# Zero products behind the last 21 units of a two-layer graph network kernel

**Trace summary.** One profiled execution on the slowest core, in us unless ns is written; L12 is line 12 of the kernel. 1 busy time (PEld: TensorE's weight loads), 2 busy tenths in 40 slices (PEclk: granted clock), 3 DMA queues, 4 the chain that ended last, 5 costly groups with the idle time before them and its releaser, 6 DMA issues.

```text
span 2064.7 us, 61162 instructions
## 1 busy us (share of the span) xinstructions
PE 1510.2 (73%) x22006; PEld 1225.4 (59%) x22006; DVE 1287.1 (62%) x3606; ACT 858.1 (42%) x2171; POOL 1496.5 (72%) x1590
## 2 busy tenths in 40 slices
PE   4776565666666767687777777777888888898887
PEld 3554454445554555565556566666666667676776
DVE  7876555765567555575556575556766647576546
ACT  5554343434344444344434344344444434344303
POOL 6777777777777777777777777777777777777730
PEclk8888777887888888898888899889999999999997
DMA  5544434433344545545444444455345544555593
GB/s 132 155 147 148 140 95 147 139 127 122 101 127 139 145 132 154 158 114 158 135 142 121 137 140 145 142 143 157 107 152 157 164 140 108 144 169 152 175 386 116
DMA packets 195124, 299.99 MB, mean 145 GB/s; under 512 B 66230, under 2 KB 132459, under 8 KB 188687
## 3 DMA queue, kind: packets, MB, share of 16 engines
q1 hardware_dynamic: 93736, 162.31, 22.2%
q0 software_dynamic: 50112, 51.41, 13.2%
q10 hardware_dynamic: 50983, 82.41, 13.1%
HBM read 187.43 MB, written 108.56 MB: 143 GB/s over the span
## 4 chain that ended last, share of the span: by engine, by line
POOL 50%; issue 21%; PE 17%; DVE 3%; DMA 3%; ACTq 2%; SPq 2%; ACT 1%; POOLq 0%; DVEq 0%
POOL gathered_rows L781 50%; PE coefs_ps L1333 3%; PE coefs_ps L1299 2%; PE node_ps L1209 2%; DMA gathered_rows<-in_x,idx 1%; ACTq L611 1%; PE types_ps L1209 1%; PE sums_ps L1209 1%; PE sums_ps L1246 1%; PE sums_ps L1233 1%; PE dense_ps L1209 1%; ACT room L1011 1%; PE sums_ps L1364 1%; PE sums_ps L1310 1%; ACTq L615 1%
## 5 line engine op out<-in xcount | busy, mean ns | idle before, releaser
L781 POOL DMA_INDIRECT gathered_rows<-in_x,idx x1559 | 1476.6, 947 | 481.0 <-issue 470.0
L1233 PE MATMUL sums_ps<-gathered_rows,chunk_factors 128*32 128x64 f32 x3118 | 98.2, 253 | 408.0 <-DMA gathered_rows<-in_x,idx 213.0
L1824 DVE TENSOR_TENSOR first_room<-first_room,dve_ps 128x1024 bf16<-128x1024 bf16 x585 | 365.1, 679 | 0.0
L1233 PEld LDWEIGHTS sums_ps<-gathered_rows,chunk_factors 128*32 128x32 f32 x3118 | 62.8, 124 | 423.4 <-DMA gathered_rows<-in_x,idx 215.5
L1011 ACT COPY room<-dense_ps 128x294 f32 x390 | 169.0, 433 | 315.0 <-PE dense_ps L1209 265.7
L1846 DVE TENSOR_TENSOR dve_ps<-coefs_ps,edges 128x32 f32<-128x32 f32 x196 | 38.7, 197 | 346.3 <-PE coefs_ps L1194 335.7
L940 ACT COPY parts<-sums_ps 128x128 f32<-128x128 f32 x196 | 52.2, 266 | 466.8 <-PE sums_ps L1233 449.9
L1011 ACT COPY room<-node_ps 128x294 f32 x390 | 168.9, 433 | 180.9 <-PE node_ps L1209 60.9
L1818 DVE TENSOR_TENSOR first_room<-dve_ps,first_room 128x1960 bf16<-128x1960 f16 (+2 forms) x260 | 238.7, 939 | 0.0
L1209 PE MATMUL dense_ps<-first_room 128*128 128x245 bf16 x1170 | 218.3, 300 | 23.9 <-DVE first_room L1824 23.8
L1209 PE MATMUL sums_ps<-first_room 128*128 128x245 bf16 (+1 forms) x1170 | 233.2, 311 | 0.0
(11 more groups left out here) (300 smaller groups left out, 2520.5 us busy)
## 6 DMA issues: line engine op xcount, KB each, us to landing
acc_room<-block_table ACTq DMA_DIRECT2D x147, 374.5 KB
block_table<-room SPq DMA_DIRECT2D x11, 2621.5 KB
type_rows<-in_edge_type SPq DMA_DIRECT2D x260, 96.0 KB
gathered_rows<-in_x,idx POOLq DMA_INDIRECT x1559
block_table<-room SPq DMA_DIRECT2D x9, 2247.0 KB
acc_room<-block_table ACTq DMA_DIRECT2D x56, 321.0 KB
block_table<-room SPq DMA_DIRECT2D x9, 1872.5 KB
block_table<-room SPq DMA_DIRECT2D x10, 1498.0 KB
```

The source lines that it names most:

```text
L781: pool.indirect_dma_start(gathered_rows[:, s, j, 0:D], None, rows, bass.IndirectOffsetOnAxis(ap=idx[:, s, j:j + 1], axis=0)).then_inc(rows ...
L1233: last = nc.tensor.matmul(parts_ps[lane:lane + LANE, D * k:D * k + D], chunk_factors[:, q, c, :], rows, start=True, stop=True)
L1824: last = nc.vector.tensor_tensor(lo_hot[:, w, q0:q1, :, :], lo_hot[:, 2, q0:q1, :, :], part_of_weights(w), ALU.mult)
```

**Starting point.**

| | before |
|---|---|
| time, median of 3 (us) | 2062.09 (2060.52 to 2067.45) |
| profiled execution, own time (us) | 2066.46 |
| its span (us) | 2064.7 |
| TensorE matmul busy | 1510.2 us, 73% |
| VectorE busy | 1287.1 us, 62% |
| GpSimd busy | 1496.5 us, 72% |
| mean granted TensorE clock | 0.867 of full speed |
| granted clock, 2030 to 2040 / 2040 to 2050 / 2050 to 2065 us | 0.83 / 0.74 / 0.50 |
| TensorE busy in those | 9.89 of 10 / 7.47 of 10 / 5.87 of 15 us |

**Reference program.**

```python
coeff = w_comp[etype]                                  # 32 edge types, 4 bases
msg = einsum('ebo,eb->eo', einsum('ei,bio->ebo', x[src], weight), coeff) * edge_weight[:, None]
x = layernorm(x + relu(segment_sum(msg, dst) + bias0))

deg = segment_sum(edge_weight with a loop of 1 per node, dst)
msg = (1 / deg)[dst] * ew * (x @ W)[src]
x = layernorm(x + segment_sum(msg, dst) + bias1)
```

**Patch.**

`no_node` is a 128 by 128 bfloat16 tile of zeros that the kernel already had. The region that the added products write, columns 192 to 319 of the bank `coefs_ps`, isn't read in this stage. Behind each of units 46 to 66 of the last stage there are 8 products, behind the last of them 32: 192 in all. They stand in TensorE's program order, and TensorE first waits once for the add of the tail chunk, which had used that bank.

```diff
+IDLE_FROM = 46
+IDLE, IDLE_LAST = 8, 32
...
+            def stay_active(n):
+
+                for _ in range(n):
+                    nc.tensor.matmul(coefs_ps[:, 192:192 + P], no_node[:, :], no_node[:, :], start=True, stop=True)
+
...
                     if u - REST_AT in TRANSFORM_AFTER:
                         transform_near(TRANSFORM_AFTER.index(u - REST_AT))
+                    if u - REST_AT == IDLE_FROM:
+                        pe.wait_ge(tail_added, 1)
+                    if u - REST_AT >= IDLE_FROM:
+                        stay_active(IDLE if u < len(UNITS) - 1 else IDLE_LAST)
                 transform_near(BATCHES - 1)
```

**Forecast.** TensorE and VectorE were taken to bound the last 40 us by turns, TensorE partly at half clock. Clock savings against 4 to 5 us of added products and smaller end effects summed near plus 1 us: 2063.0 us, from 2060.0 to 2067.5.

**After the run.** Run time stayed within half a per cent, up by 0.19%.

The kernel with the products took 2068.61 us (median of 21 runs, 2065.03 to 2073.0). In the same 21 rounds the kernel before took 2065.04 us (2060.52 to 2069.14). The ratio is 1.0019, with a 95% interval of 1.0012 to 1.0026: about 3.9 us slower, a small and certain loss.

The account below looks back on a forecast made before the run.

Parts of the forecast that it names:

- between 2 us less and 3 us more, near plus 1: Last 40 us: net of the clock savings and the added products' cost, called a shift of bottlenecks, not a gain.
- They can only pay by holding the clock at 2.4 GHz: Last stage: held clock saves about 1.8 us behind the transformation at 2029.75, about 2 to 3 us more at the end.
- 0.5 to 0.6 us each, 4 to 5 us: From 2031 to 2038, where the chain follows TensorE: eight units each lengthened by this much, 4 to 5 us in all.
- the change of product shape: Each group of eight added products: raises their cost from 0.48 us to perhaps 0.6 us.
- and the fillers mostly go into idle time: Between 2040 and 2047: VectorE's normalisation bounds the stretch, so the added products mostly fill TensorE's idle time.
- and a little more: At the last three units: full clock pays for the added products and slightly more; no separate size given.
- the 32 behind the last unit: End: about 1.9 us, outlasting VectorE's add and delaying the final transformation by about 0.9 us, which then runs 1 us quicker.
- The strongest way to the other side: Clock stays low, products cost double in nearly all 21 units: 8 us more, about 2070 us; slower by over 0.3%: 0.06.

**Why the prediction was wrong.**

The prediction was 2063.0 us (2060.0 to 2067.5), no change within 0.3%, with a sum "between 2 us less and 3 us more, near plus 1". The change costs 3.9 us (ratio 1.0019, 1.0012 to 1.0026), which is within 0.3% but more than the sum allowed, and the time of 2068.61 us lies above the range. Of the miss in the absolute time, 2.95 us is the base: the kernel before has a median of 2065.04 us over 21 runs and not the 2062.09 of its first three. With the right base the time would have lain within the range, but the sum would still have been short.

In the stretch that was changed, TensorE works through units (4 to 16 float32 products each, which VectorE then adds up) and, between some of them, transformations of finished nodes, each of which waits for VectorE's adds. The zero products stand in groups of eight behind the units.

**The main cause: the products behind units 48 to 55 take TensorE's time where TensorE is the bottleneck.** Between the transformations behind units 48 and 56 TensorE was busy for 8.30 of 8.41 us before the change, and at full clock the eight groups there cost 4.75 us (12.00 us with them and 7.25 without, in two kernels whose wait ahead of the part was filled with further products, so that the clock stayed up). With the products only behind units 46 to 56 this part took 13.50 us and the kernel was as slow as with all of them (ratio 1.0030, 1.0020 to 1.0040). With them only behind units 57 to 66 it was not slower at all (0.9996, 0.9985 to 1.0007).

**The step that failed: "They can only pay by holding the clock at 2.4 GHz. That would save about 1.8 us behind the transformation."** That is the transformation behind unit 48. The sum booked these 1.8 us, and they were not there. In front of that transformation TensorE waits for VectorE; the products behind units 46 and 47 fill only 1.4 of the 3.40 us, and behind the 2.00 us that are left the granted clock fell all the same. It was 0.77 in that part, against 0.80 before. The low clock stretches the products too: a group took 0.85 and 0.97 us there, against 0.55 at 2.4 GHz. With 24 more products in that wait, 0.55 us of it was left, the clock stayed at 1.00, and the part took 12.00 us. So 12.00 less 8.41, 3.59 us, is lost even with the clock up throughout, and the low clock costs another 1.5 to 3.1 us. Nor is the held clock worth 1.8 us: with 48 products in the wait and none elsewhere the part took 7.25 us, 1.16 less than before, since TensorE then waits for VectorE. How the loss divides between the products' time and the low clock is read from single profiles; the time of the kernel with the 24 more products (ratio 1.0005, 0.9994 to 1.0017) is compatible with a larger share for the clock. How much the low clock takes varies: the part, whose program is the same in three kernels, took 15.13, 13.50 and 13.54 us. The Trainium skill, "TensorE: Matmul & The Clock Gate", section "What's actually happening", says of the low clock at a kernel's start that how many products run at it differs from run to run. The three profiles show such a spread for a fall in the middle of a kernel.

**Right as a net cost, too small in its fixed share: a group of eight, "0.5 to 0.6 us each, 4 to 5 us" for eight units.** Between two units a group costs 0.70 us at full clock: 0.55 for itself and 0.15 that the unit behind it takes longer (0.88 for 0.73 us). The first of the eight, next to the transformation, costs 0.45. Together that is 5.35 us, of which the part showed 4.75 (12.00 for 7.25), since without them TensorE at full clock waits about 0.6 us more for VectorE. That 4.75 us lies within the forecast is in part luck, as neither the larger group nor this wait was in it. The columns were costed right. By the trace, 48 products take 2.85 us and 32 take 1.96, and the difference is 56 ns each against the forecast of 60. The Trainium skill, same page, section "Wait — 56ns, not 53.3ns?", has 55.6 ns between products of 128 columns at full clock, and the trace agrees. What was undersized is the share that doesn't depend on the columns: the forecast had 0.12 us of a group for the change of product shape, and it took 0.25. It goes with the switch between the units' products of 64 output rows and products of 128: a group that stood between a transformation and two other products of 128 output rows took 0.45 us, eight times 56 ns and nothing more.

**Right: VectorE bounds the stretch after it, "and the fillers mostly go into idle time".** With products only behind units 57 to 66, the part from the transformation behind unit 56 to the one behind unit 63 took 9.20 us where it took 9.14, although TensorE went from 6.61 us busy to the whole 9.20. Full clock gains nothing there either: in the kernel with products only behind units 46 to 56 the unit ahead of the last transformation of this part took 0.59 us and not 0.98, and TensorE waited for VectorE 1.32 us and not 0.64. Only the group behind unit 56 isn't free, as it stands ahead of the unit for which VectorE waits: in that kernel the part took 9.60 us.

**Right in direction, somewhat too pessimistic: the end.** The forecast was that full clock pays for the products at the last three units "and a little more", and that the 32 behind the last unit cost about as much as the last transformation gains. The clock rose from 0.50 to 1.00 between the last two transformations, the last one took 1.06 us in TensorE's timeline and not 1.97, and with products only behind units 57 to 66 the two last parts were 1.27 us shorter. The 32 products behind the last unit delay the last transformation, as said; without them the stretch from the transformation behind unit 63 to the last was 0.63 us shorter (6.09 for 6.72), against 0.9 forecast. They also were not needed in the one profile without them: TensorE idled for 1.10 us there and the last transformation ran just as fast (1.11 us).

**The strongest way to the other side** was that the clock stays low throughout and each group costs double, 8 us more. It happened in part: at two of the 21 groups. Put together, the whole change adds 6.03 us by its profile (+0.01, +6.72, +0.52, -0.44, -0.78 us), and that profile has the longest stay at the low clock of the three with this program up to there; the runs say 3.9 us.

**What to carry to other kernels.**

Zero products that are meant to keep TensorE's clock up are free only where TensorE waits. Go through the stage piece by piece and compare the busy time with the length: put them into the waits, ahead of the waiting instruction, and none where TensorE is busy for 8.30 of 8.41 us. The gain can't be more than the low clock costs on the chain, and part even of that goes to the next limit: with 48 products in the right wait and nowhere else, 1.16 us of it came back and 1.02 us in all, too little to be seen in the time of this kernel (0.9996, 0.9985 to 1.0006).

**What the runs showed of the hardware.**

- The granted clock fell behind a wait of 2.00 us in each of three profiles, but not always at once: the transformation of 14 products behind it took 2.62, 2.05 and 1.78 us, and the next unit of 16 products 1.70 us in all three. Behind waits of 0.62 and 0.55 us it stayed up (transformation 1.77 and 1.78 us, next unit of 16 products 0.95 us in both). One wait's length does not decide alone: in the kernel with the 48 products the clock was low again behind two waits of 0.48 and 1.43 us with one short unit between them (unit 0.98 us), while with products only behind units 46 to 56 the same two waits left it up (0.59 us), and behind the 1.10 us ahead of the last transformation it stayed up too.
- Narrow products save less than their columns: eight of 16 columns take 0.29 us from their start to the start of the unit behind, eight of 128 columns 0.55, and both make the float32 unit of 16 behind them 0.15 us longer. One narrow product takes about 27 ns (32 in 0.88 us, at the low clock), one of 128 columns 56 ns at full clock.
- A group of products of 128 output rows between units of 64 cost 0.25 us beyond its own products: 0.70 us for 0.45. Beside other products of 128 output rows it cost nothing beyond them, whatever the types (0.45 us; the third part 9.60 us for 9.14).
- TensorE at 100% busy is no sign of a bottleneck when part of the work is filler: 9.20 of 9.20 us busy took as long as 6.61 of 9.14.
